# A Trainium2 kernel of sampled attention, causal attention and experts: the order strings of all five engines replaced

## The chip, the cores and the metric

The kernel runs on one core of one Trainium2 chip. The metric is the device time of one execution in microseconds. The kernel before took 4535.47 us, the median of three runs (4533.03, 4535.47 and 4543.56).

## What is computed

32 images of 64 x 128 x 128 values pass one layer, each with 128 text tokens. On a 32 x 32 grid each image is read bilinearly, a small network gives each of the 1024 grid tokens eight sampling points, the image is read bilinearly there, and each token attends to its eight samples. The 1024 tokens and the text tokens (1152 in all) then pass a causal attention and a layer of 16 experts of which two are used per token.

```python
queries = q_feat @ W_q.T
sampled = bilinear_sample(feature_map, sampling_points)
out = jnp.einsum('bnhp,bnphd->bnhd', softmax(q . k(sampled)), v(sampled))
h = jnp.concatenate([out, txt], axis=1)
h = h + attention(layernorm(h))          # causal, one head
h = h + ffn(layernorm(h))                # top 2 of 16 experts, then layernorm
```

## The kernel before, in words

Images go in 16 pairs. A pair's work is a set of threads: **grid** (load the image, turn its rows, write a table of pixels to DRAM, compute sampling points), **tokens** (16 tiles of 128 tokens: gather eight samples, weigh the corners, turn, project, attend), **first** and **second** (the causal attention of the pair's two images), **route** and **experts** (rank the tokens, scatter their rows into blocks of experts, run the blocks), **fetch** and **end** (fetch the experts' rows back, combine, normalize, store).

The program is unrolled and software-pipelined over pairs. In period k each engine works on tokens and the first image's attention of pair k, the grid of pair k + 1, the second image's attention, the routing and the scatter of pair k - 1, and the rest of the experts, the fetch and the end of pair k - 2. Period 0 has no scatter and periods 0 and 1 have no fetch. After 15 periods one last stretch drains the pipeline.

What an engine does next is written out by hand, as a string of letters per engine. `TURNS` holds one period, `LAST` the last stretch. `strands()` gives the list behind each letter, and `period_order` takes the next stage of the list that each letter names:

```python
    left = {letter: iter([s for s in seq if s[1] in names]) for letter, seq in strands().items()}
    order = [next(left[c]) for c in TURNS[engine]]
    return [s for s in order if runs(k)[s[0]]]
```

The letters: `p` gather, `w` weigh, `t` turn samples, `k` keys and values, `v` scores and values of the samples, `s` scores of the causal attention with their softmax, `q` turning the probabilities, `a` the rest of the attention, `g` grid, `r` route, `c` scatter, `x` experts, `f` fetch, `e` end, `h` text. Engines are kept correct by semaphores alone, so that any strings that do not deadlock compute the same.

What the prediction speaks of:

- **POOL** issues only indirect DMAs. A gather `p` (L762) is eight of them, one per sampling point, into one of four buffers. A scatter `c` (L778) and a fetch `f` (L794) are one each; a pair has 16 gathers (128 DMAs), 32 scatters and 32 fetches. Gather n waits until the tile n - 4 has been weighed. The first scatter waits for the row numbers that VectorE writes at the end of `route_places` (tile `row`). The first fetch waits until the last expert rows of its pair are stored (L715). The second image's first fetch waits for the first image's `combine`.
- **The experts** run in 20 groups a pair: 0 to 7 on text tokens, 8 to 19 on scattered rows. A group is transposes (L1006), a copy by ScalarE, a first product (L1024), a relu on ScalarE, a second product (L1032), a bias on VectorE (`yx`), and a store by SP; all of it passes one PSUM bank, so that group g + 1 begins when `yx` of group g is done. SP loads a group's rows (L705) and its four weight blocks (L708) two groups ahead. The load of group 8 waits for all 32 scatters of its pair. Groups 0 to 10 stand in one period, 11 to 19 in the next.
- **TensorE**: `turn` (L871) waits for `weigh` of its tile (VectorE `prod`), `turn_tokens` (L903) for the normalized tokens `xm` of an image, `rows` (L816) for a part of the image `fm`, `score` (L942) for `score_max` of the score before it (L1496 on VectorE), since all scores use PSUM bank 4.

## Time and profile before

| what | value |
|---|---|
| median of three runs | 4535.47 us |
| profiled execution, its own time | 4544.44 us |
| its span | 4542.4 us |
| TensorE matmul busy | 3747.4 us, 82% |
| TensorE weight load busy | 3260.8 us, 72% |
| VectorE busy | 3052.3 us, 67% |
| POOL busy | 3032.9 us, 67% |
| ScalarE busy | 2231.7 us, 49% |
| mean granted TensorE clock | 0.867 |

Busy shares are means over the whole span. No engine is full, so an engine's share alone does not tell what ends last. The chain of waits follows the work back from the last instruction to whatever released it; the timelines and the busy time by stretch then tell what one period consists of. A row of a timeline gives the start, the duration, the engine, the line, the operation with the tile written and the tiles read, and in brackets how long the engine stood idle before it and what ended that.

### The profile page before, as it was taken

To read this page: it belongs to the slowest core of one execution; us is meant where nothing else is said; L and a number is where in the kernel's file an instruction comes from. 1 tells how busy PE (TensorE), PEld (TensorE's weight loads), DVE (VectorE), ACT (ScalarE), POOL (GpSimd) and SP (SyncE) were. 2 spreads that over 40 slices of the span, in tenths; PEclk is the share of its full clock that TensorE was granted. 3 is DMA by queue.
4 is the path that set the end of the run, shared out by engine and by line. 5 is a ranking of instruction groups with operands and counts; after the bars stand their busy time and mean duration, and the time that the engine had idled before them with its cause. 6 is when DMAs were issued, how large, how long until landed. Compare 5 with 4: busy or idle time off the path is not lost.

```text
span 4542.4 us, 82922 instructions
## 1 busy us (share of the span) xinstructions
PE 3747.4 (82%) x26592; PEld 3260.8 (72%) x26592; DVE 3052.3 (67%) x9244; ACT 2231.7 (49%) x5378; POOL 3032.9 (67%) x3089
## 2 busy tenths in 40 slices
PE   4577888888889888898988888898888888888863
PEld 2466777777777777787877777787777877777752
DVE  0485758677685867768585776858576685877432
ACT  2355545454555545454554545455454545554411
POOL 0666567767776777767676776767677676777152
PEclk9888989898998988898898988999798989988855
DMA  8759586684958578594857858585776848562322
GB/s 249 226 185 264 165 245 204 199 270 140 286 150 272 178 225 252 155 285 142 266 168 235 245 174 266 145 268 173 240 232 180 261 139 266 174 187 74 97 83 60
DMA packets 938629, 911.26 MB, mean 201 GB/s; under 512 B 121306, under 2 KB 822362, under 8 KB 938072
## 3 DMA queue, kind: packets, MB, share of 16 engines
q1 hardware_dynamic: 805768, 598.22, 44.0%
q0 software_dynamic: 132432, 307.74, 22.9%
q8 instruction: 218, 3.57, 0.3%
q14 instruction: 211, 1.73, 0.1%
HBM read 583.69 MB, written 323.53 MB: 200 GB/s over the span
## 4 chain that ended last, share of the span: by engine, by line
POOL 30%; PE 26%; issue 13%; SPq 10%; DMA 10%; DVE 7%; ACT 4%; POOLq 0%; DVEq 0%; ACTq 0%
POOL gath L762 13%; POOL ya L794 10%; POOL xs_d L778 7%; PE ps L1024 4%; PE ps L1032 4%; PE ps L885 3%; DMA fm<-in_x 3%; SPq L707 3%; PE ps L871 3%; DMA wx<-w_d 3%; PE ps L816 2%; SPq L708 2%; PE ps L942 2%; DMA ys_d<-yx 2%; SPq L715 2%
## 5 line engine op out<-in xcount | busy, mean ns | idle before, releaser
L762 POOL DMA_INDIRECT gath<-table,idx x2048 | 1995.9, 975 | 936.4 <-issue 635.1
L794 POOL DMA_INDIRECT ya<-ys_d,row x512 | 498.3, 973 | 373.2 <-DMA ys_d<-yx 211.6
L1232 DVE TENSOR_TENSOR prod<-gath,ps 128x1024 f32<-128x1024 f32 x512 | 617.6, 1212 | 161.0 <-DMA gath<-table,idx 128.1
L871 PE MATMUL ps<-const,prod 128*128 128x128 f32 x4096 | 610.0, 298 | 96.7 <-DVE prod L1232 94.6
L778 POOL DMA_INDIRECT xs_d<-xm,row x512 | 529.1, 1033 | 182.1 <-issue 152.9
L885 PE MATMUL ps<-w_kv,samp_t 128*128 128x128 f32 x4096 | 607.5, 296 | 29.6 <-ACT kv_sb L1048 17.3
L871 PEld LDWEIGHTS ps<-const,prod 128*128 128x128 f32 x4096 | 531.2, 157 | 117.3 <-DVE prod L1232 99.4
L885 PEld LDWEIGHTS ps<-w_kv,samp_t 128*128 128x128 f32 x4096 | 552.4, 209 | 62.1 <-issue 39.6
L1024 PE MATMUL ps<-xgt,wx 65*128 65x128 f32 x2560 | 419.5, 315 | 145.8 <-DMA wx<-w_d 95.7
L1024 PEld LDWEIGHTS ps<-xgt,wx 65*128 65x128 f32 x2560 | 370.9, 222 | 194.9 <-issue 114.6
L942 PE MATMUL ps<-k_t,q_t 128*128 128x512 f32 (+3 forms) x960 | 435.2, 537 | 77.0 <-DVE att L1496 51.8
L816 PE MATMUL ps<-const,fm 128*128 128x128 f32 x2048 | 362.0, 306 | 159.7 <-ACT rows L1048 73.3
L1032 PEld LDWEIGHTS ps<-wx,hx 128*128 128x128 f32 x2560 | 392.3, 231 | 78.7 <-ACT hx L1183 50.4
L1048 ACT ACTIVATE rows<-ps 128x512 f32<-128x512 f32 x512 | 304.3, 594 | 265.8 <-PE ps L816 262.5
L1048 ACT ACTIVATE samp_t<-ps 128x512 f32<-128x512 f32 x512 | 304.2, 594 | 264.5 <-PE ps L871 256.8
L1032 PE MATMUL ps<-wx,hx 128*128 128x64 f32 x2560 | 403.8, 312 | 26.5 <-ACT hx L1183 26.4
L1496 DVE CUSTOM_DVE_ANT_0 probs<-ps,const 128x512 f32<-128x512 f32 (+3 forms) x480 | 264.8, 552 | 229.0 <-PE ps L942 227.9
L964 PEld LDWEIGHTS ps<-v_sb,probs_t 128*128 128x128 f32 x2880 | 374.1, 197 | 55.3 <-issue 39.6
L816 PEld LDWEIGHTS ps<-const,fm 128*128 128x128 f32 x2048 | 267.0, 160 | 202.2 <-issue 90.5
L1232 DVE TENSOR_TENSOR yx<-ps,wx 128x256 f32<-128x256 f32 x320 | 134.4, 420 | 385.5 <-PE ps L1032 385.1
L964 PE MATMUL ps<-v_sb,probs_t 128*128 128x64 f32 x2880 | 385.6, 274 | 8.8 <-DVE h L1240 5.9
L1183 ACT ACTIVATE hx<-ps 128x512 f32<-128x512 f32 x320 | 191.0, 597 | 403.8 <-PE ps L1024 400.3
...
## 6 DMA issues: line engine op xcount, KB each, us to landing
...
fm<-in_x SPq DMA_DIRECT2D x256, 512.0 KB
...
```

Source lines behind the costliest of these rows:

```text
L762: pool.indirect_dma_start(out=gath[:, n % NG, p, :], out_offset=None, in_=tables[par], in_offset=bass.IndirectOffsetOnAxis(ap=idx[:, par, ...
L778: pool.indirect_dma_start(out=xs_d[par], out_offset=bass.IndirectOffsetOnAxis(ap=row[:, par, j:j + 1], axis=0), in_=xm[:, par, s // QT_N, ...
L794: pool.indirect_dma_start(out=ya[:, k, t, :], out_offset=None, in_=ys_d[par], in_offset=bass.IndirectOffsetOnAxis(ap=row[:, par, n:n + 1], ...
L816: last = pe.transpose(bank(3, r * P, r * P + P), fm[:, half, (4 * g + r) * W:(4 * g + r + 1) * W], ident)
L871: last = pe.matmul(bank(0, p * P, p * P + P), prod[h][:, (p * 2 + dx) * P:(p * 2 + dx + 1) * P], ident, is_transpose=True, start=(dx == 0) ...
L885: last = pe.matmul(bank(1, p * P, p * P + P), samp_t[n % 2][:, (4 * h + p) * P:(4 * h + p + 1) * P], w_kv[:], start=True, stop=True)
L942: pe.matmul(bank(4, 0, m), q_t[:, i * P:(i + 1) * P], k_t[:, a:a + m], start=True, stop=True).then_inc(s_ps.sem, 1)
L964: last = pe.matmul(bank(7, (i % 8) * C, (i % 8) * C + C), probs_t[n % 3][:, (k % 4) * P:(k % 4) * P + P], v_sb[:, k, :], start=(k == 0), s ...
L1024: last = pe.matmul(bank(2, n * P, n * P + P), weights_of(g)[0:XW, n, 0:F], xgt[0:XW, m * P:m * P + P], start=True, stop=True)
L1032: last = pe.matmul(bank(2, n * C, n * C + C), hx[:, n * P:n * P + P], weights_of(g)[:, n, F:F + C], start=True, stop=True)
L1048: return act.activation(dst, src, ACT.Copy)
L1232: return dve.tensor_tensor(o, a, b, op)
```

## The change

Only the strings change: `TURNS` and `LAST` of all five engines have other orders of the same letters. The strings are those of an earlier form of the kernel with two PSUM banks for scores. Here there is one, so the score products `s` are moved behind the maximum that frees it, and a short search by small moves follows. No instruction, tile, size or semaphore is added or removed. The lines of POOL, of one period and of the last stretch:

```diff
 TURNS = {
...
     "gpsimd":
-        "pppppppffffffffffffffffpfffffffffpfffffpfcfccccccccpcccccccccccccccccccccccppppp",
+        "pppppppffffffffffffffffpfppffffffccfcfffffcffcccfcpccpccccccccccccccccccccccpppp",
...
 LAST = {
...
     "gpsimd":
-        "ppppppffffffffffffpffffppfffpfffpccccccccccccccccccccccccfcfcfcpffccffccfcfffffffffffffffccccccccccc"
-        "cccccccccccccccccccccfffffffffffffffffffffffffffffffffffffffffffffffffff",
+        "pppppppffffffffffffffffppfffffffffpcfcfffffccfcccpccccccccccccccccccccccccpffffffffffffffffffffffff"
+        "fffffffccfccccccccccccccccccccccccccccccffffffffffffffffffffffffffffffff",
```

The order of the instructions at three places of a steady period. First POOL, from the first fetch of a period to its last scatter. Before:

```order
L794 DMA ya<-ys_d,row 128x64 x16
L762 DMA gath<-table,idx 128x256 x8
L794 DMA ya<-ys_d,row 128x64 x9
L762 DMA gath<-table,idx 128x256 x8
L794 DMA ya<-ys_d,row 128x64 x5
L762 DMA gath<-table,idx 128x256 x8
L794 DMA ya<-ys_d,row 128x64
L778 DMA xs_d<-xm,row 6144x65
L794 DMA ya<-ys_d,row 128x64
L778 DMA xs_d<-xm,row 6144x65 x8
L762 DMA gath<-table,idx 128x256 x8
L778 DMA xs_d<-xm,row 6144x65 x23
```

With the change, the first part of the same stretch of POOL, up to a run of three scatters:

```order
L794 DMA ya<-ys_d,row 128x64 x16
L762 DMA gath<-table,idx 128x256 x8
L794 DMA ya<-ys_d,row 128x64
L762 DMA gath<-table,idx 128x256 x16
L794 DMA ya<-ys_d,row 128x64 x6
L778 DMA xs_d<-xm,row 6144x65 x2
L794 DMA ya<-ys_d,row 128x64
L778 DMA xs_d<-xm,row 6144x65
L794 DMA ya<-ys_d,row 128x64 x5
L778 DMA xs_d<-xm,row 6144x65
L794 DMA ya<-ys_d,row 128x64 x2
L778 DMA xs_d<-xm,row 6144x65 x3
```

And the rest of that stretch of POOL with the change, up to the last scatter:

```order
L794 DMA ya<-ys_d,row 128x64
L778 DMA xs_d<-xm,row 6144x65
L762 DMA gath<-table,idx 128x256 x8
L778 DMA xs_d<-xm,row 6144x65 x2
L762 DMA gath<-table,idx 128x256 x8
L778 DMA xs_d<-xm,row 6144x65 x22
```

Before, four gathers (32 DMAs) stand between the first fetch and the last scatter and a fifth directly behind; now five (40 DMAs) stand between them, the last of them ahead of the final 22 scatters. The stretch has 96 issues before and 104 now.

Second, TensorE between the first product of group 8 and the transposes of group 10 (L1006 transposes of a group's rows, L1024 and L1032 its products, L871 and L885 a token tile's turn and its keys and values, L903 the turn of normalized tokens, L973 the gate's logits). Before, from the turn of tile 15 on that stands ahead of group 8's second product:

```order
L871 MATMUL ps<-const,prod 128x128 x8
L1032 MATMUL ps<-wx,hx 128x64 x4
L885 MATMUL ps<-w_kv,samp_t 128x128 x4
L1006 MATMUL ps<-const,xg 65x128 x4
L885 MATMUL ps<-w_kv,samp_t 128x128 x4
L1024 MATMUL ps<-xgt,wx 128x128 x4
L871 MATMUL ps<-const,prod 128x128 x8
L903 MATMUL ps<-const,xm 65x128 x3
L885 MATMUL ps<-w_kv,samp_t 128x128 x4
L903 MATMUL ps<-const,xm 65x128 x6
L1032 MATMUL ps<-wx,hx 128x64 x4
L973 MATMUL ps<-wg,xt 128x16 x9
```

With the change, from group 8's second product on:

```order
L1032 MATMUL ps<-wx,hx 128x64 x4
L871 MATMUL ps<-const,prod 128x128 x8
L885 MATMUL ps<-w_kv,samp_t 128x128 x4
L1006 MATMUL ps<-const,xg 65x128 x4
L871 MATMUL ps<-const,prod 128x128 x8
L1024 MATMUL ps<-xgt,wx 128x128 x4
L885 MATMUL ps<-w_kv,samp_t 128x128 x4
L871 MATMUL ps<-const,prod 128x128 x8
L903 MATMUL ps<-const,xm 65x128 x3
L1032 MATMUL ps<-wx,hx 128x64 x4
L885 MATMUL ps<-w_kv,samp_t 128x128 x4
L903 MATMUL ps<-const,xm 65x128 x6
```

Tile 15's turn no longer stands ahead of group 8's second product, and group 9's second product (the second L1032) stands behind one of the three L903 pieces instead of behind all three. The gate's logits (L973) move behind the transposes of group 10.

Third, TensorE at group 12 in the next period (L816 turns rows of the next image). Before:

```order
L1006 MATMUL ps<-const,xg 65x128 x4
L816 MATMUL ps<-const,fm 128x128 x4
L885 MATMUL ps<-w_kv,samp_t 128x128 x4
L871 MATMUL ps<-const,prod 128x128 x8
L1024 MATMUL ps<-xgt,wx 128x128 x4
L903 MATMUL ps<-const,xm 65x128 x3
```

With the change:

```order
L1006 MATMUL ps<-const,xg 65x128 x4
L871 MATMUL ps<-const,prod 128x128 x8
L885 MATMUL ps<-w_kv,samp_t 128x128 x4
L1024 MATMUL ps<-xgt,wx 128x128 x4
L816 MATMUL ps<-const,fm 128x128 x4
L871 MATMUL ps<-const,prod 128x128 x8
L903 MATMUL ps<-const,xm 65x128 x3
```

The first L816 of the new image moves from ahead of group 12's first product (L1024) to behind it.

## Rows read from the trace of the kernel before

**Rows 1.** The page, section 4: the chain of waits, its shares by engine and by line.

```profile
POOL 30%; PE 26%; issue 13%; SPq 10%; DMA 10%; DVE 7%; ACT 4%; POOLq 0%; DVEq 0%; ACTq 0%
POOL gath L762 13%; POOL ya L794 10%; POOL xs_d L778 7%; PE ps L1024 4%; PE ps L1032 4%; PE ps L885 3%; DMA fm<-in_x 3%; SPq L707 3%; PE ps L871 3%; DMA wx<-w_d 3%; PE ps L816 2%; SPq L708 2%; PE ps L942 2%; DMA ys_d<-yx 2%; SPq L715 2%
```

**Rows 2.** Two stretches, one period: length, busy us (x count) per engine, PEclk, DMA share, GB/s.

```profile
core 0: us, PE busy (x) PEld busy (x) DVE busy (x) ACT busy (x) POOL busy (x), PEclk, DMA share, GB/s
2258.90:2385.10 126.20, 109.16 (x832) 94.34 (x831) 110.19 (x360) 70.69 (x177) 97.17 (x96) 0.95 0.60 178
2385.10:2521.20 136.10, 117.54 (x830) 103.97 (x829) 78.26 (x216) 67.03 (x158) 93.85 (x96) 0.84 0.81 247
```

**Rows 3.** Timeline of POOL: start, duration, line, operation [idle before <-releaser].

```profile
2258.91 1.34 POOL L794 DMA_INDIRECT ya<-ys_d,row  x1 [4.22 <-DMA ys_d<-yx]
...
2384.09 0.96 POOL L778 DMA_INDIRECT xs_d<-xm,row  x1 [0.30 <-issue]
2385.36 1.37 POOL L762 DMA_INDIRECT gath<-table,idx  x1 [0.31 <-issue]
...
2394.61 0.95 POOL L762 DMA_INDIRECT gath<-table,idx  x1 [0.30 <-issue]
...
2521.25 0.95 POOL L794 DMA_INDIRECT ya<-ys_d,row  x1 [2.90 <-DMA ys_d<-yx]
2522.50 0.95 POOL L794 DMA_INDIRECT ya<-ys_d,row  x1 [0.30 <-issue]
...
2784.17 0.95 POOL L794 DMA_INDIRECT ya<-ys_d,row  x1 [4.32 <-DMA ys_d<-yx]
```

**Rows 4.** Timeline of VectorE in the same stretch.

```profile
2398.11 1.22 DVE L1232 TENSOR_TENSOR prod<-gath,ps 128x1024 f32<-128x1024 f32 x1 [7.64 <-DMA gath<-table,idx]
...
2400.86 0.28 DVE L1240 SCALAR_TENSOR_TENSOR h<-ps,att,h 128x64 f32<-128x64 f32 x1
```

**Rows 5.** Timeline of TensorE from expert group 8 to group 19.

```profile
2393.93 1.13 PE L1024 MATMUL ps<-xgt,wx 65*128 65x128 f32 x8 [3.11 <-DMA wx<-w_d]
...
2399.39 1.97 PE L871 MATMUL ps<-const,prod 128*128 128x128 f32 x8 [4.16 <-DVE prod L1232]
2401.16 1.81 PE L1032 MATMUL ps<-wx,hx 128*128 128x64 f32 x8
...
2407.59 1.04 PE L871 MATMUL ps<-const,prod 128*128 128x128 f32 x8
2409.43 0.54 PE L903 MATMUL ps<-const,xm 128*65 128x128 f32 x3 [0.80 <-ACT xm L1128]
...
2412.80 1.00 PE L1032 MATMUL ps<-wx,hx 128*128 128x64 f32 x8
...
2434.27 0.66 PE L816 MATMUL ps<-const,fm 128*128 128x128 f32 x4 [2.12 <-DMA fm<-in_x]
...
2441.59 1.00 PE L1032 MATMUL ps<-wx,hx 128*128 128x64 f32 x8
...
2512.90 1.00 PE L1032 MATMUL ps<-wx,hx 128*128 128x64 f32 x8
```

**Rows 6.** Waits of ten periods, 1115.3 to 3743 us: us in total, times, longest.

```profile
DVE prod L1232 <- DMA gath<-table,idx: 57.5, 10, 8.3
...
PE ps L942 <- DVE att L1496: 38.2, 12, 6.9
```

**Rows 7.** VectorE writing the row numbers of the scatter, first part of a period.

```profile
L1232 DVE TENSOR_TENSOR row<-routing x1: 193/193/193, 2320.8 to 2320.8; 128x32 uint32<-128x32 f32 x1
```

**Rows 8.** Line 1378, once in each pair: first and last start.

```profile
L1378 DVE COPY ps<-corner_w x16: 679/695/696, 134.2 to 4009.0; 128x512 f32<-128x512 f32 x16
```

**Rows 9.** Scatters and fetches of the last stretch (counts, first and last start).

```profile
L778 POOL DMA_INDIRECT xs_d<-xm,row x32: 955/970/1464, 4158.9 to 4220.2; - x32
L794 POOL DMA_INDIRECT ya<-ys_d,row x32: 941/947/990, 4079.4 to 4222.7; - x32
L778 POOL DMA_INDIRECT xs_d<-xm,row x32: 957/962/1152, 4344.6 to 4384.3; - x32
```

More of the change, by code:

```diff
@@ L256 @@
-        "aewveeaexewevaxvxeaxxeaxvaxaeeveegaeegexavevggeeaexavevvaawxvaavvgaxgxxexvgagxvaevaeaxvavwwvxavvxxvv"
-        "vvvwavxavaaaaxxavaaaaawaaaaavvvvvvvvvvvvvxvaaaaavavaaaaaaxvaaa",
+        "waawaaaxwaaaaaaaaaawwvvwxvwavxvavavawavvvvvxvaavxvwaawvavxvvvaaavvwavwaxavavvaxvwawvaaxavvvvvvaavawv"
+        "avaavwvvaavavwvavaaaaaaaaaaaaaaavvvevewevevevveevaaaavwaeaevaaaveaavvveeevawwaarvavwvaveevevvaararra"
+        "rveaaeaaaarrarrevaaerrravwxverrvewvxggggxvggvgeggegvggggegegggwgggaxegeeagvaxvgxaxaavgxvgeavxaavaaev"
@@ L258 @@
+        "veaxavaeexeaxeweaveeexaeexewevgeageaevgxvaxaveeeeeveeegxaggxxxxveeggeavaaxxvxxvavvwaaxvvvwvvvxavvvxv"
+        "xvavwaxwavaaxaaaaaaaaaavaawvavvvvvvvvxvvvvvvaaaaaaaaxaaaavvaaa",
     "gpsimd":
-        "pppppppffffffffffffffffpfffffffffpfffffpfcfccccccccpcccccccccccccccccccccccppppp",
+        "pppppppffffffffffffffffpfppffffffccfcfffffcffcccfcpccpccccccccccccccccccccccpppp",
     "sync":
-        "ggxgxxxggxxxggxgxxghxxxgxggxxgggxghxggggggggexxxxxexxxxx",
+        "gxgxxggxgxxgxxgxxgxxggxxxghxggggxgggggggghxegxxxexxxxxxx",
@@ L269 @@
+        "qaqaaktaakaakttkktkrttkxkxxaatxkaaatasxsskxqtaqsaxxqsksaqstsxaqsxaqksaxqtsxqksktxaaxqaqxsskxqsaqtxqa"
+        "qtkqxaakatxaxtxkxktxaxkaaaxxxxxxaxaxaaaxaxssxxqsxaqxqxsxaxxasxqsxxsasxxxqxqsxqxsaqaxxassqaqsasqqsaqa"
+        "aaqaqaaaaarxxxxxxxxxxxxxxxxxxxxxxxxxxxxxxxxxxxxxxxxxxxxxxxxxxxxx",
     "scalar":
-        "xxaaaaatxatxttxkxtxkaxtvkxtkxtkvxtkxtkxvtkxtkxvtkxtkkvaxtkxtvkaktvksqtksqskvqstqskqqtskvqqsqqsqqtstk"
-        "qkqqeeeaaaaaatttataavaaaaxaxkavxtktkvakskxqvksxqsqstqktvxksxqqvsqqxsqqxsqqsqqtqtkkaaaaavaxxaaaxaaaxa"
@@ L272 @@
[L272 removed]
+        "xxttkxtkaatxaaaaaaxvakxtsstqxqktxsvxqkxxkstxxvtqxksxsxqqtktqxtvxsqktkqtsqvkqqskqtqqavatkaakaaktvktak"
+        "vttkktxvaxakaatakaaxaeeeavstsxkqqstsqsqxvqkqsxtqkstkqxeteekqxsvqxqsqtkvqqktqvxxtkxtkxavktaaakaaxvxax"
+        "xaxaaxaaaaaxaxsqsxxqsqxxsxxsqxxxqxsqxqsqxqsqqqsqqqaaaaaaaxxxeeexxxexxeexxxxxxxxxxxxxxxxxxxxxxxxxeeee"
         "ee",
     "vector":
[L275 removed]
@@ L281 @@
-        "eeeeeeeeeeeeeeeeeexeeeexxxxxeeeeeeeeeeeeeeeeeeeeeeeeeeeeeeeeeeeeeeeeeeeeeeeeeeeeeeeeee",
+        "wawaaaaaxawwaaaaaaaavwvvxwwvvaaxvvwvvavvavavxavxvavwaavvaxvaaawvvaxavwvavwaxavwvvwvxaawavvvavvwvvvaa"
+        "aaavavvaavwvaaavvaaaaaaaaaaaaaavwvvveeveevevveaaeavaaweaaaavvveaavavwaverevvawveaeveavveaaeverarvarr"
+        "araaaewravaavaaavrvxvevrerrwvrrvvrwvxeeeeeewexaxaevvxeaavaxvaaaxxevxavaaaveawaeevexexaxaxeeeevaevvva"
+        "aeeaeexeexeveveeaeeeweevxxaxxaeexxavxvexaxvwaxvaxvvvavvawvvvxvvvavxwvavxvxaaaawaaxvaaawaaaavavvaavvx"
@@ L282 @@
+        "vvvvvvvvvaaaaaaavxaaaavaaaaavaaaaaaaaaxaaaaaxaaxaaaxaaaxaaaaxaaxaaaxaaaxaaaaaaaaaaaaaaaaaaaaaaaaaaae"
+        "eeeaeaeeeeaaeaaaaeaeaeaareerearrrerrrearraeerrrrexeeexxexexeeeeexexeeeeexxxeeexxxxexexeeeeeexeexeeee"
+        "exxxexxxxxxexexxxxxxxxxxxxxxeeeeeeeeeeeeeeeeeeeeeeeeeeeeeeeeeeeeeeeeeeeeeeeeeeeeeeeeee",
     "gpsimd":
-        "ppppppffffffffffffpffffppfffpfffpccccccccccccccccccccccccfcfcfcpffccffccfcfffffffffffffffccccccccccc"
-        "cccccccccccccccccccccfffffffffffffffffffffffffffffffffffffffffffffffffff",
+        "pppppppffffffffffffffffppfffffffffpcfcfffffccfcccpcccccccccccccccccccccccccpffffffffffffffffffffffff"
```

29 lines of the change are left out of this document (8 added, 21 removed).

## Prediction

> **What bounds the kernel now.** I read the chain of waits first, since no engine is full. POOL has 30% of it, more than TensorE's 26%, and its three lines there are gather, fetch and scatter [rows 1]. So the order of POOL's DMAs counts, though POOL is busy only 67% of the span. The timeline of POOL then shows the period as a loop of two stretches [rows 3]. The first goes from the first fetch (2258.91) to the end of the last scatter (2384.09 + 0.96 = 2385.05): 126.1 us. In it POOL runs 96 DMAs [rows 2], and behind the first of them the idle time shown is the issue gap of 0.30 us alone. The second goes from there to the next first fetch (2521.25), which waits for the last expert store: 136.2 us. Together 262.3 us; the next first fetch (2784.17) comes 262.9 us later. The loop closes because group 8 of the experts can be loaded only when all scatters are done, groups 8 to 19 run one after the other, and the fetch waits for the last of them.
>
> In the second stretch I followed TensorE [rows 5]. Group 8's first product starts 8.9 us after the last scatter, having waited for its weights. Then TensorE stands 4.16 us for the turn of tile 15, because that tile's gather was issued behind the last scatter (2385.36 to 2394.61 [rows 3]) and VectorE itself idled 7.64 us for it [rows 4]. Over ten periods that VectorE wait comes to 57.5 us in 10 times, so it is there in each [rows 6]. Behind it on VectorE stands the end of the first image's attention (h, 2400.86 [rows 4]); the normalized tokens that depend on it reach TensorE at 2409.43 [rows 5]. Group 9's second product, behind three such turns in TensorE's order, starts at 2412.80 [rows 5], 27.8 us after the last scatter.
>
> **The change, part by part.** It adds and removes no instruction, so each term is a wait or a place in a queue.
>
> 1. *The first stretch gets longer.* It holds 104 DMAs instead of 96: the gather of tile 15 now stands ahead of the last 22 scatters. Two neighbouring fetches start 1.25 us apart, and the eight gathers behind the last scatter took 9.25 us for seven steps, 1.32 us each [rows 3]. Eight more cost 10.0 to 10.6 us; I take 10.0, the spacing of a POOL that waits for nothing. Nothing covers this: everything behind the last scatter waits for it.
>
> 2. *The wait for tile 15 goes.* With its gather some 29 us ahead of the last scatter (22 scatters by about 1.3), neither VectorE nor TensorE waits there. What is late next? Group 8's weights set its first product as before, 8.9 us after the last scatter. From there two limits run to group 9's second product. By VectorE: five attention matmuls behind the first product (about 1.2 us, an estimate from the 1.00 us of L1032's four), then 8.6 us from h to the first normalized turn (2400.86 to 2409.43), then 0.4 us for that turn: with 0.9 us for the product itself 20.0 us after the last scatter, 7.8 earlier than now. By TensorE's order: ten pieces of four or eight matmuls, of which the largest take 1.04 us at the full clock and 1.97 at the low one [rows 5], about 9 us in all or 18, which gives 17.9 or 26.9 us, the latter 0.9 earlier than now. So the gain is 0.9 to 7.8 us, and I take 4.3, the middle, since the clock was low for about half of this place before. The row on this: after the 4.16 us wait the turn of L871 takes 1.97 us, against 1.04 at 2407.59 [rows 5], a low clock (1.2 GHz) after a wait and a full one (2.4 GHz) later. The change puts a wait there too, since TensorE comes to group 8 with the same work and POOL is 10 us later. The Trainium skill, in "TensorE: Matmul & The Clock Gate", section "HAM oscillation — how this bites in real kernels", says that an idle gap of TensorE re-throttles its clock and the work behind starts cold; that speaks against this change, and the row agrees. By it alone the gain would be the 0.9 us of the low clock; with the clock staying full it would be 7.8.
>
> 3. *The image rows behind group 12's first product.* Before, rows of the next image stood ahead of it, and TensorE waited 2.12 us there for the image part [rows 5]. Now they stand behind it. I take the 2.1 us as gained; the bounds are 0 (the part is late there too) and 2.1.
>
> 4. *Groups 12 to 19.* From group 12's second product to group 19's it is 71.3 us (2441.59 to 2512.90 [rows 5]). The new order has the same pieces in this stretch, some moved by one or two groups. On SP each group's load passes one image load or table more or less than before, and its place moves by one item at most. I take no difference. As bounds: TensorE is idle 136.1 - 117.5 = 18.6 us in the whole second stretch [rows 2]; less the 4.2 and 2.1 counted above 12.3 are left, of which a new order may save or add half: 6 us either way.
>
> 5. *The moved scores.* In ten periods TensorE waited 38.2 us for the maximum that frees the score bank, 3.8 a period [rows 6]. None of it stands among the waits that I listed on the chain, so I cost this at nothing; what hides it is POOL's first stretch, in which TensorE is busy 109.2 of 126.2 us [rows 2].
>
> 6. *The last stretch.* Between its first fetch and its last scatter stand 110 DMAs before and 96 now: -14 x 1.25 = -17.5 us on a way of 141.7 us (4079.4 to 4220.2 + 0.96 [rows 9]). Against that, the last pair's scatters stood behind 13 fetches (first fetch 4322.4) and ended at 4384.3 + 0.96, 62.9 us later [rows 9]; now 32 fetches stand ahead of the last of them, 64 DMAs or 79.7 us: +16.8. I take 0 for the sum, with 17 us either way.
>
> The sum for a period: 10.0 - 4.3 - 2.1 = +3.6 us. The loop with fetch and scatter runs in 13 periods (15, of which two have no fetch; the pairs start at 134.2 to 4009.0 [rows 8]). 13 x 3.6 = 47 us. The profiled execution took 4544.4 us by its own time (span 4542.4), 9 us above the median of the runs; so it would become 4591, and the median of 4535.5 becomes **4582 us**.
>
> **The rivals.**
>
> *Faster: the experts run tighter.* If TensorE's clock comes back soon behind the scatter (term 2 at 7.8) and groups 12 to 19 save 3 us of the idle time, a period is 10.0 - 7.8 - 2.1 - 3 = -2.9 us: -38 us, 4498. It decides from a second stretch under 126.2 us on. For it speaks that the gather at the end is the one wait that VectorE and TensorE share there. Against it speaks that the clock was low just behind waits.
>
> *Nothing changes.* The second stretch gives back just the 10 us: about 4536. The Trainium skill, in "Perfetto Trace Analysis", section "Identifying the Most-Contended Engine", would have the engine of highest occupancy sought and improved. Here that is TensorE with 82%, whose work the change leaves alone, and by that rule the time stays. As a mechanism: TensorE's 226.7 us of busy time in the two stretches [rows 2] would set the period, and POOL's order would not show. The chain of waits speaks against it [rows 1].
>
> *Slower still: the first scatter waits for its row numbers.* It is now the 48th DMA from the first fetch on (before the 56th), due 47 x 1.25 = 58.8 us after it. VectorE wrote the row numbers at 2320.8 + 0.2 [rows 7], 62.1 us after the first fetch. If routing stays where it is, POOL stands 3.3 us in the first stretch: 13 x (3.6 + 3.3) = 90 us, 4625. It decides where routing ends over 58.8 us after the first fetch; some spread of the DMAs above 1.25 us and an earlier place of routing on VectorE speak against it.
>
> **How the numbers follow.** What a measurement of this kernel can tell from no change is about 0.2%, 9 us. My forecast has 0.42, the row numbers' wait 0.15, no change 0.11, the tighter experts 0.32. So slower 0.57, the same 0.11, faster 0.32. For the range: term 2 can move by 3.4 us a period, term 4 by some 4, the last stretch by 17 in all; together about 5 us a period or 70 in all. I reach to 4490, which takes in the faster case at its price, and to 4660, which takes in the row numbers' wait and half of term 4's bound. Below and above it lie about 0.2.
>
> **What would show it.** Right: in the timeline of POOL 104 DMAs and about 136 us from the first fetch to the last scatter; no VectorE wait for the gather behind the last scatter; TensorE idle some 5 to 10 us at L1006 of group 8 for the scattered rows; the second stretch at about 130 us. Wrong: a period under 262 us, or a first stretch of 126 us in spite of 104 DMAs, or a long POOL wait in it for weighed tiles.

## The result, and the profile after

| kernel | median | lowest to highest | runs | ratio to before, 95% interval |
|---|---|---|---|---|
| before | 4532.31 us | 4513.23 to 4543.56 | 7 | |
| after | 4580.16 us | 4560.17 to 4586.50 | 7 | 1.0116, 1.0095 to 1.0137 |

The change makes the kernel 1.2% slower. The predicted 4582 us is met within 2 us, but the runs below show that this sum was right by luck, through errors that cancel: of the 47 us that it gave the periods 14 came, and 38 came from the last stretch, which it had at 0. Inside the change, four of the five engines' strings make the kernel 2.7% faster, and POOL's string and the last stretch take back more than that.

The profiled execution of after took 4586.5 us (span 4584.4). The chain of waits of after, by engine and by line:

```profile
PE 35%; POOL 22%; DVE 12%; issue 11%; SPq 8%; DMA 7%; ACT 5%; another core or an unknown queue 0%; POOLq 0%; DVEq 0%; ACTq 0%
POOL xs_d L778 9%; POOL ya L794 7%; POOL gath L762 6%; PE ps L871 6%; PE ps L885 5%; PE ps L1032 4%; PE ps L1024 4%; PE ps L942 3%; PE ps L964 3%; DMA fm<-in_x 3%; PE ps L816 2%; SPq L707 2%; DMA wx<-w_d 2%; SPq L715 2%; DMA ya<-ys_d,row 2%
```

POOL has 22% where it had 30% [rows 1], TensorE 35% where it had 26%. The gather (L762) fell from 13% to 6%. One period of after, as stretches of the length, the busy time of each engine with its count, TensorE's granted clock as a share of full speed, DMA share and GB/s:

```profile
core 0: us, PE busy (x) PEld busy (x) DVE busy (x) ACT busy (x) POOL busy (x), PEclk, DMA share, GB/s
2248.90:2384.10 135.20, 117.27 (x851) 100.92 (x849) 114.88 (x375) 73.18 (x183) 103.33 (x104) 0.90 0.60 180
2384.10:2512.50 128.40, 114.02 (x815) 101.75 (x815) 74.53 (x204) 65.45 (x154) 83.94 (x89) 0.84 0.82 250
2384.10:2409.50 25.40, 19.46 (x112) 18.41 (x111) 13.95 (x45) 7.74 (x19) 19.28 (x21) 0.66 0.67 195
```

Beside [rows 2]: the first stretch, from the first fetch to the last scatter, has 104 DMAs on POOL and 135.2 us (before 96 and 126.2); the second has 128.4 us (before 136.1). Over all 13 periods the first stretch has a mean of 134.5 us against 125.7, the second, over 12, of 129.8 against 137.2. The last row is the beginning of the second stretch up to group 9's second product, with a granted clock of 0.66. The timeline of POOL in this period:

```profile
2249.20 0.94 POOL L794 DMA_INDIRECT ya<-ys_d,row  x1 [0.30 <-issue]
...
2308.18 0.95 POOL L794 DMA_INDIRECT ya<-ys_d,row  x1 [0.30 <-issue]
2309.43 0.99 POOL L778 DMA_INDIRECT xs_d<-xm,row  x1 [0.30 <-issue]
...
2345.36 0.98 POOL L762 DMA_INDIRECT gath<-table,idx  x1 [0.30 <-issue]
...
2383.26 0.96 POOL L778 DMA_INDIRECT xs_d<-xm,row  x1 [0.30 <-issue]
2384.52 0.98 POOL L762 DMA_INDIRECT gath<-table,idx  x1 [0.30 <-issue]
...
2512.72 0.94 POOL L794 DMA_INDIRECT ya<-ys_d,row  x1 [0.30 <-issue]
```

The first scatter begins 60.2 us behind the first fetch (2309.43 - 2249.20) and 0.30 us behind the DMA ahead of it: POOL did not wait for the row numbers here, and no such wait shows in the first stretch of any of the 13 periods, so that rival is out. Nor does POOL wait there for weighed tiles. Tile 15's gather begins at 2345.36, 38.9 us ahead of the end of the last scatter (2383.26 + 0.96). The DMA behind the last scatter is a gather for the next period. TensorE behind the last scatter, in the timeline:

```profile
2387.78 1.12 PE L1006 MATMUL ps<-const,xg 128*65 128x128 f32 x4 [2.46 <-DMA xg<-xs_d]
...
2392.87 2.05 PE L1024 MATMUL ps<-xgt,wx 65*128 65x128 f32 x8 [2.37 <-DMA wx<-w_d]
...
2396.74 1.91 PE L1032 MATMUL ps<-wx,hx 128*128 128x64 f32 x8
2398.45 1.92 PE L871 MATMUL ps<-const,prod 128*128 128x128 f32 x8
...
2408.45 1.00 PE L1032 MATMUL ps<-wx,hx 128*128 128x64 f32 x8
```

TensorE waits 2.46 us at L1006 of group 8 for the scattered rows and 2.37 us for the weights of its first product. Then the first product takes 2.05 us, the second 1.91 and the turn of tile 14 (L871) 1.92, the low level of the clock (1.2 GHz). Ten periods of waits (1094.6 to 3736.5 us; us in total, times, longest):

```profile
PE ps L1006 <- DMA xg<-xs_d: 35.5, 19, 4.1
...
PE ps L942 <- DVE att L1496: 7.7, 20, 0.5
```

The wait of VectorE for tile 15's gather [rows 6] is not in this list any more, and TensorE's wait for the maximum that frees the score bank is down from 38.2 us to 7.7. TensorE's two waits at group 8, for the scattered rows and for the weights behind them, have together a mean of 5.6 us over the 13 periods; before they have 1.2, from five periods of 13, one of which is that of [rows 5].

### The profile page after: what moved, and what is told of

Same layout as the page of the kernel before. It is cut to its first block, busy times and chain, and to the rows that moved or that the text cites. A ratio compares the mean times of both kernels' runs of the same rounds, so it can differ in the third digit from the quotient of the medians.

```text
span 4584.4 us, 82922 instructions
## 1 busy us (share of the span) xinstructions
PE 3801.7 (83%) x26592; PEld 3297.6 (72%) x26592; DVE 3049.9 (67%) x9244; ACT 2226.7 (49%) x5378; POOL 3008.4 (66%) x3089
## 4 chain that ended last, share of the span: by engine, by line
PE 35%; POOL 22%; DVE 12%; issue 11%; SPq 8%; DMA 7%; ACT 5%; another core or an unknown queue 0%; POOLq 0%; DVEq 0%; ACTq 0%
POOL xs_d L778 9%; POOL ya L794 7%; POOL gath L762 6%; PE ps L871 6%; PE ps L885 5%; PE ps L1032 4%; PE ps L1024 4%; PE ps L942 3%; PE ps L964 3%; DMA fm<-in_x 3%; PE ps L816 2%; SPq L707 2%; DMA wx<-w_d 2%; SPq L715 2%; DMA ya<-ys_d,row 2%
## 5 line engine op out<-in xcount | busy, mean ns | idle before, releaser
L762 POOL DMA_INDIRECT gath<-table,idx x2048 | 1981.0, 967 | 1023.5 <-issue 665.7
L871 PE MATMUL ps<-const,prod 128*128 128x128 f32 x4096 | 616.8, 301 | 110.0 <-ACT samp_t L1048 65.6
L871 PEld LDWEIGHTS ps<-const,prod 128*128 128x128 f32 x4096 | 537.0, 158 | 132.4 <-issue 74.7
L885 PE MATMUL ps<-w_kv,samp_t 128*128 128x128 f32 x4096 | 609.4, 297 | 25.8 <-ACT samp_t L1048 17.3
L778 POOL DMA_INDIRECT xs_d<-xm,row x512 | 519.0, 1014 | 163.8 <-issue 154.8
L885 PEld LDWEIGHTS ps<-w_kv,samp_t 128*128 128x128 f32 x4096 | 559.6, 210 | 75.5 <-issue 35.6
L1024 PE MATMUL ps<-xgt,wx 65*128 65x128 f32 x2560 | 434.8, 323 | 167.6 <-DMA wx<-w_d 99.7
L1024 PEld LDWEIGHTS ps<-xgt,wx 65*128 65x128 f32 x2560 | 383.4, 229 | 217.5 <-issue 114.7
L942 PE MATMUL ps<-k_t,q_t 128*128 128x512 f32 (+3 forms) x960 | 463.0, 568 | 58.6 <-DVE att_m L1496 28.1
L964 PEld LDWEIGHTS ps<-v_sb,probs_t 128*128 128x128 f32 x2880 | 408.5, 213 | 88.5 <-issue 69.2
L1048 ACT ACTIVATE probs_t<-ps 128x512 f32<-128x512 f32 (+3 forms) x480 | 234.6, 489 | 478.6 <-PE ps L954 465.6
L964 PE MATMUL ps<-v_sb,probs_t 128*128 128x64 f32 x2880 | 420.0, 291 | 39.8 <-DVE h L1240 35.6
L1032 PE MATMUL ps<-wx,hx 128*128 128x64 f32 x2560 | 408.8, 314 | 33.8 <-ACT hx L1183 33.7
L1032 PEld LDWEIGHTS ps<-wx,hx 128*128 128x128 f32 x2560 | 391.2, 233 | 59.4 <-ACT hx L1183 53.8
L816 PE MATMUL ps<-const,fm 128*128 128x128 f32 x2048 | 345.0, 295 | 85.7 <-DMA fm<-in_x 38.0
L1048 ACT ACTIVATE kv_sb<-ps 128x512 f32<-128x512 f32 x512 | 303.8, 593 | 140.6 <-DVE h L1232 73.9
```

Source lines behind the costliest of these rows:

```text
L762: pool.indirect_dma_start(out=gath[:, n % NG, p, :], out_offset=None, in_=tables[par], in_offset=bass.IndirectOffsetOnAxis(ap=idx[:, par, ...
L778: pool.indirect_dma_start(out=xs_d[par], out_offset=bass.IndirectOffsetOnAxis(ap=row[:, par, j:j + 1], axis=0), in_=xm[:, par, s // QT_N, ...
L816: last = pe.transpose(bank(3, r * P, r * P + P), fm[:, half, (4 * g + r) * W:(4 * g + r + 1) * W], ident)
L871: last = pe.matmul(bank(0, p * P, p * P + P), prod[h][:, (p * 2 + dx) * P:(p * 2 + dx + 1) * P], ident, is_transpose=True, start=(dx == 0) ...
L885: last = pe.matmul(bank(1, p * P, p * P + P), samp_t[n % 2][:, (4 * h + p) * P:(4 * h + p + 1) * P], w_kv[:], start=True, stop=True)
L942: pe.matmul(bank(4, 0, m), q_t[:, i * P:(i + 1) * P], k_t[:, a:a + m], start=True, stop=True).then_inc(s_ps.sem, 1)
```

## The experiments

Each run has its own runs of the kernel before on the same chip; medians of before were 4514.5 to 4529.2 us there, so kernels measured on different chips are compared by their ratios.

| label | POOL's string | other four strings | last stretch | median | ratio to before, 95% interval |
|---|---|---|---|---|---|
| new_periods_old_last | new | new | old | 4534.68 | 1.0030, 1.0011 to 1.0048 |
| old_periods_new_last | old | old | new | 4555.33 | 1.0083, 1.0057 to 1.0109 |
| four_new_then_old | new in 4 of 15 | new in 4 of 15 | old | 4517.43 | 0.9982, 0.9961 to 1.0004 |
| pool_order_alone | new | old | old | 4626.41 | 1.0236, 1.0207 to 1.0265 |
| all_but_pool | old | new | old | 4394.21 | 0.9729, 0.9704 to 0.9754 |
| gather_15_back | new, 96 DMAs | new | old | 4425.38 | 0.9801, 0.9779 to 0.9823 |
| gather_14_back | old, 88 DMAs | new | old | 4394.80 | 0.9698, 0.9672 to 0.9724 |
| old_strings_88 | old, 88 DMAs | old | old | 4514.08 | 1.0008, 0.9985 to 1.0032 |
| first_half_new | old | half new | old | 4461.41 | 0.9846, 0.9817 to 0.9874 |
| one_score_later | old | old, one letter moved | old | 4515.05 | 0.9965, 0.9949 to 0.9981 |
| last_groups_old | new | new | old from group 11 on | 4552.19 | 1.0076, 1.0053 to 1.0100 |
| last_fetches_old | new | new | old from its last pair's fetch on | 4573.13 | 1.0118, 1.0093 to 1.0142 |

**Periods or last stretch?** The strings of the periods and those of the last stretch are changed one without the other. Against after, and against before (SyncE's line, the other engines' alike):

```diff
 LAST = {
...
     "sync":
-        "xxxxxxhxxxxxxxxxxxxexhxxxxxxxxxxxxxxxxxxxxxxexxxxxexxxxexxxxxxxxxxxxxxxxxxxxxxee",
+        "hxxxxxxxxxxxxxxxxxxehxxxxxxxxxxexxxxxxxxxxxxxxxxxxxxxxxxexxxxxxxxxxxxxxexxxxxee",
```

```diff
 LAST = {
...
     "sync":
-        "hxxxxxxxxxxxxxxxxxxehxxxxxxxxxxexxxxxxxxxxxxxxxxxxxxxxxxexxxxxxxxxxxxxxexxxxxee",
+        "xxxxxxhxxxxxxxxxxxxexhxxxxxxxxxxxxxxxxxxxxxxexxxxxexxxxexxxxxxxxxxxxxxxxxxxxxxee",
```

> The changed strings in the 15 periods, the last stretch in its old order. Theory A (from the two traces: the start gains 24 us, each steady period costs 1.4 us, the last stretch costs 49 us): what is left is -24 + 12 x 1.4 = -7 us, so about 4525 us, 0.2% under the kernel before; the profile shows 104 DMAs and about 134 us in the first stretch. Theory B (the prediction's sum: +3.6 us in each of 13 periods, nothing in the last stretch): about 4579 us.

> The old strings in the 15 periods, the last stretch in its new order. Theory A: the last stretch costs 49 us by itself, so about 4581 us, as slow as the whole change; from the first fetch of the last period string to the end some 750 us instead of 703. Theory B: the last stretch weighs nothing, 4532 us, with 17 us either way.

The periods cost 0.30%, the last stretch 0.83%; together 1.13%, and the whole change 1.16%. Theory B falls: its 4579 us for the periods are out of the interval, and the last stretch weighs 38 us where the prediction had none and theory A 49. Theory A is nearer, though the periods came out 0.3% slower and not 0.2% faster. The lead at the start of the program that it speaks of was then tried as a kernel of its own:

```diff
-    order = [next(left[c]) for c in TURNS[engine]]
+    order = [next(left[c]) for c in (FIRST_TURNS if k < FIRST_PERIODS else TURNS)[engine]]
```

> The changed strings in the first four periods alone, the old ones in the eleven behind, the last stretch in its old order. Theory A: the first fetch of the fourth period comes 18 us earlier (1188.6 instead of 1207.1 us in the two traces) and this stays to the end: about 4514 us, 0.4% under the kernel before and faster than both. Theory B: two or three longer periods and nothing gained: 4532 + 2 x 3.6 = 4539 us. A third way: the lead is lost again in the old periods, since they wait for something that does not depend on when they begin: 4532 us.

10.6 us faster by the medians, with an interval that just takes in no change, so not shown; in its profile the lead is 12 us at the first fetch of which the expectation speaks (1195.1 instead of 1207.4 us) and 10 us at the last period's (3829.6 instead of 3839.7 us). A small gain at most.

**POOL's string or the other four?** Against before, and against new_periods_old_last:

```diff
     "gpsimd":
-        "pppppppffffffffffffffffpfffffffffpfffffpfcfccccccccpcccccccccccccccccccccccppppp",
+        "pppppppffffffffffffffffpfppffffffccfcfffffcffcccfcpccpccccccccccccccccccccccpppp",
```

```diff
     "gpsimd":
-        "pppppppffffffffffffffffpfppffffffccfcfffffcffcccfcpccpccccccccccccccccccccccpppp",
+        "pppppppffffffffffffffffpfffffffffpfffffpfcfccccccccpcccccccccccccccccccccccppppp",
```

> Of the change only POOL's string of the periods: the gather of tile 15 goes ahead of the last 22 scatters, the other engines and the last stretch are as before. By the prediction's terms 1 and 2 as they stand: the first stretch takes 104 DMAs and 10 us more (some 136 us), VectorE's 5.7 us wait for that gather is gone and at most 4.2 us of TensorE's; 13 x (10 - 4.2) = +75 us, 4607 us, and up to +43 us more if the first scatter, now the 48th DMA, waits 3.3 us for its row numbers. Theory A': the gather moved alone pays for itself, since the second stretch gives back what the first takes: 4532 us.

The two stretches of one period, and the waits of ten periods (1389.4 to 4077.7 us), of pool_order_alone:

```profile
2294.70:2431.50 136.80, 112.20 (x844) 98.01 (x843) 111.37 (x365) 71.88 (x177) 103.97 (x104) 0.89 0.57 170
2431.50:2563.40 131.90, 113.81 (x817) 100.85 (x817) 77.08 (x213) 65.90 (x158) 84.72 (x89) 0.86 0.82 248
```

```profile
DVE ya L1232 <- DMA ya<-ys_d,row: 150.8, 20, 11.3
...
PE ps L942 <- DVE att L1496: 115.8, 13, 12.8
```

and the first of these two waits in the ten periods of before:

```profile
DVE ya L1232 <- DMA ya<-ys_d,row: 70.9, 16, 6.5
```

The first stretch has its 104 DMAs and a mean of 137.2 us (before 125.7), the second 130.8 (before 137.2). So +5.1 us a period in this execution, 66 us in 13, and 98 us by the medians (the profiled execution of before lies 16 us above the median that was measured beside this run, that of pool_order_alone 12 us below its own): the gather does not pay for itself. Term 2's gain is there: group 9's second product comes 23.2 us behind the last scatter instead of 27.7 (means of 12 periods), 4.5 us earlier. The wait for the row numbers, for which the expectation allowed 3.3 us a period, comes to 8.4 us in the ten periods together. What the prediction did not name is another wait: with gathers and scatters ahead of the last fetches the fetched rows come later, VectorE's `combine` stands for them (`ya`, 150.8 us instead of 70.9), and behind it in VectorE's queue stands the maximum that TensorE needs, 115.8 us in 13 times where it was 38.2 [rows 6].

> The changed strings of TensorE, ScalarE, VectorE and SyncE in the periods, POOL's string and the last stretch as before: the counterpart of the run with POOL's string alone, which cost 98 us where all strings together cost 13.6. If the parts simply add up, these four strings gain 85 us by themselves: 4443 us. If they pay only together with POOL's string (theory C: VectorE's new order asks for tile 15 early and stands behind the last scatter for its gather, longer than the 5.7 us of before, and TensorE with it), the first stretch is back at 126 us and the second is as long as before or longer, 137 to 145 us: 4500 to 4620 us, and a wait of VectorE for the gather in each period.

The four strings alone make the kernel 2.7% faster. The parts add up, and more than that: -2.7% and +2.4% alone, +0.3% together, so POOL's string costs 3.0 points on top of the four, 136 us. Theory C falls. Two stretches, the beginning of the second up to group 9's second product, TensorE there, and the waits of ten periods (1320.1 to 3848.5 us), of all_but_pool:

```profile
2173.70:2297.60 123.90, 108.66 (x783) 93.52 (x781) 107.64 (x356) 68.24 (x174) 94.68 (x96) 0.89 0.65 188
2297.60:2425.90 128.30, 116.45 (x882) 103.38 (x883) 81.81 (x223) 70.19 (x163) 92.69 (x97) 0.89 0.84 258
2297.60:2321.60 24.00, 21.29 (x179) 19.87 (x179) 20.56 (x64) 12.29 (x27) 18.21 (x20) 1.00 0.68 192
```

```profile
2306.23 0.60 PE L1006 MATMUL ps<-const,xg 128*65 128x128 f32 x4
...
2308.73 1.11 PE L1024 MATMUL ps<-xgt,wx 65*128 65x128 f32 x8
...
2310.74 1.06 PE L1032 MATMUL ps<-wx,hx 128*128 128x64 f32 x8
2311.64 1.04 PE L871 MATMUL ps<-const,prod 128*128 128x128 f32 x8
...
2320.56 1.00 PE L1032 MATMUL ps<-wx,hx 128*128 128x64 f32 x8
```

```profile
DVE ya L1232 <- DMA ya<-ys_d,row: 55.3, 10, 6.0
...
DVE prod L1232 <- DMA gath<-table,idx: 16.7, 12, 4.3
...
PE ps L942 <- DVE att L1496: 7.5, 20, 0.5
```

With the gather of tile 15 still behind the last scatter, group 9's second product begins 23.0 us after that scatter (2320.56 - 2297.6), earlier than in after, where the gather had been moved ahead for it (24.3 us, 2408.45 - 2384.1). In VectorE's and TensorE's new order other work stands in front of tile 15, so the wait for the gather is 16.7 us in ten periods (before 57.5). TensorE does not stand for scattered rows at group 8 (its two waits there have a mean of 0.1 us a period), the granted clock is 1.00 up to group 9 where it is 0.66 in after, and the same three groups of matmuls take 1.11, 1.06 and 1.04 us instead of 2.05, 1.91 and 1.92.

**The eight DMAs, or the interleaving?** In all the new POOL string fetches, scatters and gathers are also mixed. Here only tile 15's gather goes back (against new_periods_old_last):

```diff
     "gpsimd":
-        "pppppppffffffffffffffffpfppffffffccfcfffffcffcccfcpccpccccccccccccccccccccccpppp",
+        "pppppppffffffffffffffffpfppffffffccfcfffffcffcccfcpccccccccccccccccccccccccppppp",
```

> The changed strings in the periods, but with the gather of tile 15 moved back behind the last scatter on POOL (fetches and scatters interleaved as in the change), old last stretch. By term 1 the first stretch loses 8 DMAs and 10 us (from 134.5 to some 125 us). By term 2 the second stretch gains a VectorE wait for that gather of at least 4.3 us. Prediction's terms: -10 + 4.3 = -5.7 us a period, 4534.7 - 13 x 5.7 = 4461 us. Theory C (VectorE's new order has much work behind tile 15, so the wait costs 10 us or more): 4535 us or above.

0.9801 against 1.0030: the eight DMAs cost 2.3 points, some 104 us, 8 us in each of 13 periods, more than the prediction's 5.7. The first stretch is back at 124.1 us. TensorE waits at group 8 for neither rows nor weights any more. What is left to all_but_pool, 0.7 points, is the price of the mixing: group 8's first product stands 138.8 us behind the first fetch instead of 135.4 (means of 13 periods).

**Is fewer better still?** Tile 14's gather goes behind the last scatter too, once with the new four strings (against all_but_pool) and once with the old ones (against before). The edit is the same:

```diff
     "gpsimd":
-        "pppppppffffffffffffffffpfffffffffpfffffpfcfccccccccpcccccccccccccccccccccccppppp",
+        "pppppppffffffffffffffffpfffffffffpfffffpfcfcccccccccccccccccccccccccccccccpppppp",
```

> The kernel of the run with the four changed strings and POOL's old one (4394 us), with the gather of tile 14 moved behind the last scatter too, so 88 DMAs in the first stretch. Theory F (each DMA ahead of the last scatter costs its 1.25 us and what is behind it is partly covered): first stretch 124.1 - 10 = 114 us; tile 14 is turned some 9 us and tile 15 some 6 us later behind the last scatter, so the second stretch grows by 6 to 9 us; 13 x (-1 to -4) = -13 to -52 us: 4342 to 4381 us. Rival G (tile 14 is on the way, and VectorE and TensorE wait the full 10 us for it, or TensorE is what fills the first stretch): 4394 us or above.

> The kernel before with the gather of tile 14 moved behind the last scatter on POOL, nothing else: 88 DMAs in the first stretch. With the four new strings this edit changed nothing (4394.8 us against 4394.2), since TensorE began group 8's first product 135 us behind the first fetch at 96 and at 88 DMAs. Theory P (the prediction's: with the old strings POOL sets the loop at 96 DMAs): first stretch 115.5 us, group 8's first product some 128 us behind the first fetch instead of 135.3, less what tile 14 is then late; 12 x (-3 to -7) = -36 to -84 us: 4445 to 4495 us. Theory T (in the old order TensorE is already as late as POOL at 96 DMAs, so only more than 96 cost): group 8's first product stays at 135 to 139 us and the time at 4520 to 4570 us.

Neither time a gain clear of the noise: 0.9698 against 0.9729, with intervals that overlap, and 1.0008. The stretches of gather_14_back with TensorE's first product of group 8:

```profile
2174.80:2287.90 113.10, 98.51 (x746) 83.94 (x745) 99.68 (x332) 65.33 (x170) 86.31 (x88) 0.94 0.67 196
2287.90:2426.70 138.80, 121.77 (x919) 108.68 (x918) 90.45 (x247) 73.14 (x169) 100.34 (x105) 0.89 0.81 246
```

```profile
2309.44 1.11 PE L1024 MATMUL ps<-xgt,wx 65*128 65x128 f32 x8
```

The first stretch is 10.8 us shorter than in all_but_pool (113.1 instead of 123.9), the second 10.5 us longer (138.8 instead of 128.3), and group 8's first product begins 134.6 us behind the first fetch (2309.44 - 2174.80), as it did with 96 DMAs (2308.73 - 2173.70 = 135.0). The same of old_strings_88:

```profile
2226.60:2341.10 114.50, 99.23 (x754) 85.53 (x753) 99.33 (x331) 64.36 (x165) 87.76 (x88) 0.96 0.62 186
2341.10:2482.40 141.30, 121.69 (x906) 108.06 (x905) 89.28 (x245) 73.80 (x172) 102.91 (x105) 0.90 0.79 247
```

```profile
2355.89 1.51 PE L871 MATMUL ps<-const,prod 128*128 128x128 f32 x8 [2.66 <-DVE prod L1232]
...
2364.85 1.11 PE L1024 MATMUL ps<-xgt,wx 65*128 65x128 f32 x8
```

Here it is 138.3 us (2364.85 - 2226.60), and 135.0 before ([rows 2, 5]: 2393.93 - 2258.9). TensorE comes to group 8 through its own order at some 135 to 139 us, whether POOL is done at 113 or at 125. With 104 DMAs it is 144.0 us in after (2392.87 - 2248.90). The edit also makes tile 14 late, which is the other half of rival G; the 2.66 us at L871 are that, but over the 13 periods they have a mean of 1.0 us, and in gather_14_back there is no such wait. TensorE's waits at group 8 for rows and weights are 0 in both runs, against 1.2 us a period before and 5.6 in after. So POOL and TensorE were level at 96 DMAs, within a microsecond or two: more of them lengthen the period, fewer give nothing that can be told from the noise. Rival G, by its second half, and theory T hold.

**Where do the four strings gain?** In first_half_new they rule in each period from group 11 to the first fetch, the old ones from there on. TensorE's string, against before (the other three alike):

```diff
     "tensor":
-        "xxtxtkxgktxagtagktxagxaxgagxktatgxsksxqgsxgtaqgxksqgaxgsxgqgxsaxsagtgskxgtgxsxqgkxgqtgqxkxtxgsxqagxk"
-        "gsagxtqagqastgskgqsgasakgqaaqtqagqaagkgtgkaaggakgagtgkgtgkgtkgrgtgkgtgkgtgkgxgaagxtgxgkgaagxaatskxsk"
+        "xxtxtkxtkxgtagkgtxagaagaxaxgstxksgxtqsgaxsqgxkgxaqgxkxgsgxtgagsxtgxsqgxtgksxgagkxqgxsxgqaqsaxtktsxqg"
+        "kxtxgsgagqtkaqgsgqsgasakgqaaqtqagqaagkgtgkaaggakgagtgkgtgkgtkgrgtgkgtgkgtgkgxgaagxtgxgkgaagxaatskxsk"
         "qxtsxaqsqagsagxqsksxxtxqsqatsqxasakqsxqasqaxaxsaqxtssqkxaakqtqaktxqaxatxkxkxtakaaxaxxx",
```

> Where do the four strings gain? Old POOL string and old last stretch; in each period the four changed strings rule from group 11 to the first fetch, the old ones from there to group 10 of the next. From the traces: from the end of group 10 to the next first fetch the mean is 99.6 us before and 95.8 with the four strings, from the last scatter to the end of group 10 37.6 and 32.7, the first stretch 125.7 and 124.1. If each place keeps its own gain: -3.8 us a period here, 13 x 3.8 = 49 us, and up to 15 us more at the start of the program: 4455 to 4475 us. If the gain of the other places (scores, tile 15) is made by the work that the first half has done early: about 4400 us. If the first half alone is of no use: 4520 to 4530 us.

1.5% of the 2.7% come from this half, 68 us, as expected if each place keeps its own gain. In one_score_later a single score product moves on TensorE:

```diff
     "tensor":
...
-        "gsagxtqagqastgskgqsgasakgqaaqtqagqaagkgtgkaaggakgagtgkgtgkgtkgrgtgkgtgkgtgkgxgaagxtgxgkgaagxaatskxsk"
-        "qxtsxaqsqagsagxqsksxxtxqsqatsqxasakqsxqasqaxaxsaqxtssqkxaakqtqaktxqaxatxkxkxtakaaxaxxx",
+        "gsagxtqagqastgskgqsgasakgqaaqtqagqaagkgtgkaaggakgagtgkgtgkgtkgrgtgkgtgkgtgkgxgaagxtgxgkgaagxaatskxsk"
+        "qxtxasqsqagsagxqsksxxtxqsqatsqxasakqsxqasqaxaxsaqxtssqkxaakqtqaktxqaxatxkxkxtakaaxaxxx",
```

> The kernel before with one edit on TensorE alone: the third score product of the first image (the one that waits 3.7 us a period for the maximum that frees the bank) goes two places back, behind the second product of an expert and the attention product next to it. The prediction's term 5: the wait shrinks or goes (43 us in 12 periods before), but POOL's first stretch covers it, so the time stays: 4520 to 4530 us, the first stretch 125.7 us as before. Rival H: the wait is on the path and its 43 us come off: about 4480 us.

Waits of ten periods (1363.9 to 3978.1 us) of one_score_later, and below them the third of these waits in the ten periods of before:

```profile
PE ps L1032 <- ACT hx L1183: 61.9, 20, 8.4
...
PE ps L942 <- DVE att L1496: 6.2, 16, 0.4
DVE prod L1232 <- DMA gath<-table,idx: 5.5, 3, 3.3
```

```profile
PE ps L1032 <- ACT hx L1183: 7.7, 14, 0.7
```

32 us of TensorE's wait are gone in ten periods, and 52 us of VectorE's wait for the gather with it, and the time falls by 0.35%, 16 us. But the edit puts a wait in the place of the one that it takes away: the expert's second product, now with no score ahead of it, stands for ScalarE's relu, 61.9 us where it was 7.7, and TensorE reaches group 8 later (139.1 us behind the first fetch instead of 135.4, means of 13 periods). So the run shows that the 43 us of rival H do not come off with this edit. It does not show what the wait for the maximum is worth by itself, and term 5 stays neither shown nor refuted.

**What costs in the last stretch?** From one point on everything left is issued in the old order, against the whole change (POOL's line, the same in both; in the first run the other engines' strings change from group 11 of the last full pair on, in the second from the last pair's first fetch on):

```diff
 LAST = {
...
     "gpsimd":
-        "pppppppffffffffffffffffppfffffffffpcfcfffffccfcccpcccccccccccccccccccccccccpfffffffffffffffffffffff"
-        "fffffffccfccccccccccccccccccccccccccccccffffffffffffffffffffffffffffffff",
+        "pppppppffffffffffffffffppfffffffffpcfcfffffccfcccpcccccccccccccccccccccccccpfffffffffffffccccccccccc"
+        "cccccccccccccccccccccfffffffffffffffffffffffffffffffffffffffffffffffffff",
```

> The whole change, but from the end of group 10 of the last full pair on (at 4249.9 us) everything left is issued in the old kernel's order: the last image's attention between groups 11 to 19, and 13 fetches instead of 32 ahead of the last scatters. Theory D (the new order runs groups 11 to 19 ahead of the attention, at the low clock, and leaves the rest of it behind group 19, where routing waits for it): group 19 ends 10 to 20 us earlier, routing some 20 us behind it instead of 48, first fetch to last scatter 63 us instead of 92; 30 to 46 us in all, so 4534 to 4550 us. Theory E (only the fetches ahead of the last scatters cost, term 6): -17 us, 4563 us.

> The whole change, but from the last pair's first fetch on (at 4327.5 us) everything left is issued in the old order, so 13 fetches and not 32 stand ahead of its scatters, while the attention left behind group 19 is as in the change. Theory D: the first scatter waits for its row numbers anyhow (written at 4377.5 us, 49 us behind the first fetch), so first fetch to last scatter stays at about 91 us and the time at 4578 to 4580 us. Theory E (19 fetches fewer, 1.25 us each, less 6 us: term 6): about -17 us, 4563 us.

The writing of the row numbers and the last pair's scatters (min/median/max ns, first to last start) of last_groups_old, then of last_fetches_old:

```profile
L1232 DVE TENSOR_TENSOR row<-routing x1: 193/193/193, 4347.2 to 4347.2; 128x32 uint32<-128x32 f32 x1
L778 POOL DMA_INDIRECT xs_d<-xm,row x32: 955/959/1155, 4348.3 to 4388.0; - x32
```

```profile
L1232 DVE TENSOR_TENSOR row<-routing x1: 194/194/194, 4370.1 to 4370.1; 128x32 uint32<-128x32 f32 x1
L778 POOL DMA_INDIRECT xs_d<-xm,row x32: 954/959/1162, 4371.2 to 4410.9; - x32
```

With the old order only from the last pair's first fetch on, the row numbers are written at 4370.1 us, 47 us behind the first fetch (4323.1), the scatters begin right behind them, and first fetch to last scatter takes 89.0 us (92.1 in after); the ratio is that of the whole change. So the 19 fetches are not what ends last, and theory E falls. With the attention between groups 11 to 19 the row numbers come at 4347.2 us and the way is 63.3 us, as theory D has it; but group 19 does not end earlier (109.0 us behind the last scatter of that stretch, after 109.9, before 97.6), and the whole gain is 0.4 points, some 18 us, with intervals that just touch, below the 30 to 46 expected. In the profiles the way from the last period's first fetch to the end is 752 us in after, 716 here and 703 before; these single executions show more of a gain than the ratios do. For comparison after itself: TensorE's timeline behind group 19, whose second product ends at 4325.3 us, then the row numbers and the last pair's scatters:

```profile
4325.10 1.19 PE L964 MATMUL ps<-v_sb,probs_t 128*128 128x64 f32 x8
...
4347.22 0.69 PE L964 MATMUL ps<-v_sb,probs_t 128*128 128x64 f32 x2 [0.37 <-ACT probs_t L1048]
4353.03 1.90 PE L903 MATMUL ps<-const,xm 128*65 128x128 f32 x6 [5.12 <-ACT xm L1128]
...
4356.97 3.38 PE L973 MATMUL ps<-wg,xt 65*128 65x16 f32 x15 [0.57 <-ACT xt L1048]
```

```profile
L1232 DVE TENSOR_TENSOR row<-routing x1: 193/193/193, 4377.5 to 4377.5; 128x32 uint32<-128x32 f32 x1
```

```profile
L778 POOL DMA_INDIRECT xs_d<-xm,row x32: 954/959/1927, 4154.2 to 4214.4; - x32
L794 POOL DMA_INDIRECT ya<-ys_d,row x32: 940/944/1282, 4091.0 to 4167.6; - x32
L778 POOL DMA_INDIRECT xs_d<-xm,row x32: 954/958/1287, 4378.6 to 4419.6; - x32
```

23 us of attention are left behind group 19, then 5.12 us of waiting for the normalized tokens; the gate's logits (L973) begin at 4356.97 where they began at 4323.72 before. Of the three rows of scatters and fetches the first two answer to [rows 9]: fetches from 4091.0, last scatter 4214.4 + 0.95, so 124.4 us where it was 141.7.

## Why the number was right and the reasons half wrong

1. *The first stretch gets longer*: right. +10.0 was predicted; the means give +8.8 between the two kernels, and where POOL's string alone differs +10.6 with the new four strings (124.1 in all_but_pool, 134.7 in new_periods_old_last) and +11.5 with the old (125.7, 137.2).
2. *The wait for tile 15 goes*: it went, but less came of it than was priced, because the step took the gather's move for the only thing that takes this wait away. Group 9's second product came 2.8 us earlier (24.9 instead of 27.7 us behind the last scatter, means of 12 periods; predicted 4.3, bounds 0.9 to 7.8). POOL's string alone gives 4.5 us (23.2 in pool_order_alone), about the predicted size. The four strings with the gather left where it was give 4.9 (22.8 in all_but_pool), since most of the same wait goes by their order (VectorE's, 16.7 us in ten periods instead of 57.5). So the two gains do not add, while the cost of term 1 does, and both together give less than either: TensorE now waits at group 8 for POOL, as the prediction said it would. From the last scatter to group 9's second product the mean granted clock over 13 periods is 0.85 before, 0.68 in after, 0.96 in all_but_pool. The Trainium skill's rule in "TensorE: Matmul & The Clock Gate", section "HAM oscillation — how this bites in real kernels", is that a long enough idle gap makes the work behind it start cold. The traces of after and all_but_pool go that way; in pool_order_alone, which waits 4.8 us a period at group 8 against 5.6 in after, the clock is 0.84, so the waits alone do not give the 0.68.
3. *Image rows behind group 12's first product*: -2.1 predicted; group 12's second product is 3.7 us earlier, 2.8 of which it had from group 9, so -0.9.
4. *Groups 12 to 19*: 0 +- 6 predicted, -2.8 measured (71.3 us to 68.5, from second product to second product, means). Another -0.9 lies between group 19 and the next first fetch, which the sum did not have.
5. *The moved scores*: 0 predicted; one of them moved alone gave 0.35% in a run that brought a new wait with it, so the term's size is not shown.
6. *The last stretch*: the step that failed by its size. 0 +- 17 predicted, +38 us measured. The first of its two pieces came as priced, -17.3 us on the way to the last scatter of the last pair but one. The second, from the last pair's first fetch to its last scatter, came to +29.1 instead of +16.8, because routing waited for the attention. What the sum left out are the ways from a last scatter to the next first fetch: +9.4, +11.8 and +5.3. These five make +38.3 in the two profiles.

The sum for a period was +3.6; the traces give +8.8 - 7.4 = +1.4, and the two places where the program gained and lost outside it (24 us at the first pair's first fetch, 661.6 instead of 685.2, and 38 at the end) cancel in part. The ledger by the ratios: the four strings -2.7 points, POOL's string on top +3.0, the last stretch +0.9; +1.2 in all.

The deeper fault is the reading of what bounds the kernel. From POOL's 30% of the chain I took it that POOL sets the loop and TensorE follows. The chain follows what came last, by however little. POOL and TensorE reached group 8 together, and the runs at 88 and 104 DMAs show the two sides of that. The rival of tighter experts came nearest to what the four strings bring, and POOL's string hid it: in all_but_pool a period is 10.3 us shorter (252.6 us against 262.9), 8.7 of it in the second stretch, which the rival had 12.9 shorter. The rule of the Trainium skill in "Perfetto Trace Analysis", section "Identifying the Most-Contended Engine", is to seek the engine of highest occupancy, which is TensorE here with 82%. As a forecast that the time stays, as the prediction had it, it did not hold. As a question it led further than the chain: what shortened the period was the order of TensorE's work and of what it waits for, while taking DMAs out of POOL's first stretch gave nothing clear of the noise.

Still open: which of the four engines' strings gains, how the other 1.2 points divide between scores, tile 15 and the rest, and why groups 11 to 19 of the last stretch stay slow in last_groups_old; none of it was tried.
